# Layer 1 attention: probabilities transposed on TensorE, the weighted sum of 16 heads as one matmul a sequence, output rows in two halves

### What is the reference?

```python
ckv = x @ Wkva
kv_latent, k_rope = (ckv[:, :, :R], ckv[:, :, R:])          # R = 16
kv = (kv_latent @ Wkvb).reshape(b, t, H, NOPE).transpose(0, 2, 1, 3)   # H = 16
...
att = jnp.einsum('bhqd,bhkd->bhqk', q, k) / jnp.sqrt(jnp.float32(D))
att = jnp.where(mask, att, jnp.float32(-jnp.inf))
att = jax.nn.softmax(att, axis=-1)
y = jnp.einsum('bhqk,bhkd->bhqd', att, v)                   # v = kv, padded with zeros
y = y.transpose(0, 2, 1, 3).reshape(b, t, H * D)
return y @ Wo
```

### What was edited?

Instead of VectorE's turn of the probabilities, TensorE transposes them in 128 x 128 tiles into a PSUM bank (`t_ps`, 4 transposes for a group, two groups a step), and ScalarE moves each bank to `p_t`. There the partitions hold 4 heads x 32 keys. The latents are laid out block-diagonally over 4 heads (`lat_bd`, two buffers where `lat_v` had three), so that one matmul a sequence gives all 16 heads: 64 rows out, 128 columns. Even and odd sequences go to the lower and the upper 64 rows. `w_o` grows from two to four matrices, and the output projection works in two 64-row halves that go into the two banks of the input projections; `x_ps` is gone, its bank is that of `t_ps`. In TensorE's list the output projection moves ahead of the block's first input projection, and VectorE's addition into `y_f` (now in two halves) moves to the start of its iteration. The zeroing of `lat_v` goes.

```diff
...
             k_r = sb(ph, "k_r", [P, 2, 2, BLK])
             k_l = sb(ph, "k_l", [P, 2, BLK])
             lat_t = sb(ph, "lat_t", [P, GPB, SEQ, 2, R])
-            lat_v = sb(ph, "lat_v", [P, 3, GPB, SEQ, 4, R])
+            lat_bd = sb(ph, "lat_bd", [P, 2, SPB, HG, R])
             rows = sb(ph, "f_rows", [P, 3, 4 * W])
             stat = sb(ph, "f_stat", [P, 3, 3, PAIR * H1])
-            prob = sb(ph, "f_prob", [P, 2, 4, PAIR, HG, S])
-            o_sb = sb(ph, "f_o_sb", [P, 2, 2, SPB2, PAIR * SEQ, S])
+            p_t = sb(ph, "f_p_t", [P, 2, PAIR, 4, SEQ, S])
+            o_sb = sb(ph, "f_o_sb", [P, 2, SPB // 2, 4, S])
             s_ps = ps(ph, "f_s_ps", [P, 4, BLK])
-            o_ps = ps(ph, "f_o_ps", [P, PAIR * SEQ, 2, S])
-            x_ps = ps(ph, "f_x_ps", [P, BLK])
+            o_ps = ps(ph, "f_o_ps", [P, BLK])
+            t_ps = ps(ph, "f_t_ps", [P, BLK])
             q_ps = [ps(ph, f"q_ps{r}", [P, BLK]) for r in range(2)]
...
                 def project_in(blk, part):
                     if part == 0:
                         after(pe, f_ql, 4 * blk - 2)
+                        after(pe, f_added, 2 * (blk - 2) - 1)
                         pe.matmul(bank(K4)[:], wk[:], tokens(blk), start=True, stop=True).then_inc(f_k4, 1)
                         after(pe, f_ql, 4 * blk)
+                        after(pe, f_added, 2 * (blk - 2))
                         rope(blk, 0, ROPE0)
                     if part == 1:
                         pe.wait_ge(f_kt, blk + 1)
...
                                          skip_group_check=True)
                     ins_.then_inc(f_scored, 1)
 
+                def turn_back(n, gg):
+                    pe.wait_ge(f_scaled, n + 1)
+                    after(pe, f_moved, PAIR * n + gg)
+                    chunks = rows[:, n % 3, :].rearrange("p (m g c) -> p m g c", m=4, g=PAIR)
+                    for m in range(4):
+                        ins_ = pe.transpose(t_ps[:, m * P:(m + 1) * P], chunks[:, m, gg, :], ident)
+                    ins_.then_inc(f_back, 1)
+
                 def weigh(n):
+                    blk = n // SPB2
                     if n % SPB2 == 0:
-                        pe.wait_ge(f_lv, n // SPB2 + 1)
-                    pe.wait_ge(f_back, n + 1)
+                        pe.wait_ge(f_lv, blk + 1)
+                    pe.wait_ge(f_moved, PAIR * (n + 1))
                     after(pe, f_kept, n)
                     for gg in range(PAIR):
-                        g = n % SPB2 * PAIR + gg
                         for s in range(SEQ):
-                            for a in range(2):
-                                for m in range(4):
-                                    heads = prob[:, n % 2, m, gg].rearrange("p (j a) q -> p j a q", a=2)[:, :, a, :]
-                                    ins_ = pe.matmul(o_ps[32 * m:32 * m + 32, gg * SEQ + s],
-                                                     lat_v[:, n // SPB2 % 3, g, s, 2 * a:2 * a + 2], heads,
-                                                     start=(a == 0), stop=(a == 1))
+                            seq = (n % SPB2 * PAIR + gg) * SEQ + s
+                            at = (gg * 2 + s // 2) * P
+                            ins_ = pe.matmul(o_ps[64 * (s % 2):64 * (s % 2) + 64, at:at + P], lat_bd[:, blk % 2, seq],
+                                             p_t[:, n % 2, gg, :, s, :], start=True, stop=True)
                     ins_.then_inc(f_weighed, 1)
 
                 def project_out(blk):
+                    now = min(blk + 3, NBLK)
+                    after(pe, f_ql, 4 * now)
+                    after(pe, f_added, 2 * blk)
                     pe.wait_ge(f_kept, SPB2 * blk + SPB2)
-                    after(pe, f_added, blk)
-                    for j in range(2):
-                        ins_ = pe.matmul(x_ps[:], w_o[:, j, :], o_sb[:, blk % 2, j], start=(j == 0), stop=(j == 1))
+                    for m in range(4):
+                        for e in range(2):
+                            half = slice(64 * e, 64 * e + 64)
+                            ins_ = pe.matmul(bank(e)[:, 0:BLK // 2], w_o[half, m, :], o_sb[half, blk % 2, :, m, :],
+                                             start=(m == 0), stop=(m == 3))
                     ins_.then_inc(f_projected, 1)
 
                 for t in range(F_STEPS):
+                    n = t - F_BACK
+                    if 0 <= t - F_OUT < STEPS and (t - F_OUT) % SPB2 == SPB2 - 1:
+                        project_out((t - F_OUT) // SPB2)
+                    if 0 <= n < STEPS:
+                        turn_back(n, 0)
                     if t < STEPS:
                         project_in(t // SPB2, t % SPB2 * 2)
-                    if 0 <= t - F_OUT < STEPS and (t - F_OUT) % SPB2 == SPB2 - 1:
-                        project_out((t - F_OUT) // SPB2)
                     if 0 <= t - F_SCORE < STEPS:
                         score(t - F_SCORE)
+                    if 0 <= n < STEPS:
+                        turn_back(n, 1)
                     if t < STEPS:
                         project_in(t // SPB2, t % SPB2 * 2 + 1)
-                    if 0 <= t - F_BACK < STEPS:
-                        weigh(t - F_BACK)
+                    if 0 <= n < STEPS:
+                        weigh(n)
 
             @block.scalar
             def _(eng):
...
                     after(act, f_qp, 2 * blk + k - 1)
                     act.activation(q_raw[:, k, :], bank(use)[:], ACT.Copy).then_inc(f_raw, 1)
 
+                def move(n, gg):
+                    act.wait_ge(f_back, PAIR * n + gg + 1)
+                    after(act, f_weighed, n - 1)
+                    act.activation(p_t[:, n % 2, gg].rearrange("p m s q -> p (m s q)"), t_ps[:], ACT.Copy).then_inc(f_moved, 1)
+
                 for t in range(F_STEPS):
                     blk, half = t // SPB2, t // SPB2 % 2
+                    if 0 <= t - F_BACK < STEPS:
+                        move(t - F_BACK, 0)
                     if t < STEPS and t % SPB2 == 1:
                         raw(blk, 0, ROPE1)
                     if 0 <= t - F_SUM < STEPS:
                         n = t - F_SUM
                         act.wait_ge(f_shifted, n + 1)
                         act.activation(rows[:, n % 3, :], rows[:, n % 3, :], ACT.Exp).then_inc(f_exped, 1)
+                    if 0 <= t - F_BACK < STEPS:
+                        move(t - F_BACK, 1)
                     if t < STEPS and t % SPB2 == 0:
                         for m in range(2):
                             act.wait_ge(f_sel, 2 * blk + m + 1)
...
                             for a in range(2):
                                 act.activation(q_l[:, half, :, j, a, :], by_s(bank(LAT0 + j)[:]), ACT.Copy,
                                                scale=c("half")[:, a:a + 1]).then_inc(f_ql, 1)
-                        if blk == 0:
-                            act.wait_ge(f_zero, 1)
-                        after(act, f_weighed, SPB2 * (blk - 2))
-                        for s in range(SEQ):
-                            ins_ = act.activation(lat_v[:, blk % 3, :, s, 0:4:3, :], lat_t[:, :, s, :, :],
-                                                  ACT.Copy, scale=c("quarter")[:, s:s + 1])
+                        after(act, f_weighed, SPB2 * (blk - 1))
+                        for h in range(HG):
+                            ins_ = act.activation(lat_bd[:, blk % 2, :, h, :], lat_t[:].rearrange("p g s a r -> p (g s) a r")[:, :, 0, :],
+                                                  ACT.Copy, scale=c("quarter")[:, h:h + 1])
                         ins_.then_inc(f_lv, 1)
                     if 0 <= t - F_BACK < STEPS:
                         n = t - F_BACK
                         act.wait_ge(f_weighed, n + 1)
                         after(act, f_projected, n // SPB2 - 1)
-                        act.activation(o_sb[:, n // SPB2 % 2, :, n % SPB2].rearrange("p j x q -> p x j q"), o_ps[:],
-                                       ACT.Copy).then_inc(f_kept, 1)
+                        act.activation(o_sb[:, n // SPB2 % 2, 4 * (n % SPB2):4 * (n % SPB2) + 4].rearrange("p x m q -> p (x m q)"),
+                                       o_ps[:], ACT.Copy).then_inc(f_kept, 1)
 
             @block.gpsimd
             def _(eng):
...
                     pool.tensor_tensor(q_a[:, half, :, hg, :], by_s(q_raw[:, k, :]), over_s(c("q_cos")), ALU.mult)
                     pool.tensor_tensor(q_b[:, half, :, hg, :], by_s(q_raw[:, k, :]), over_s(c("q_sin")), ALU.mult).then_inc(f_qp, 1)
 
-                pool.memset(lat_v[:], 0.0).then_inc(f_zero, 1)
                 for t in range(F_STEPS):
                     if t < STEPS and t % SPB2 == 1:
                         turn_queries(t // SPB2, 0)
...
                     v.tensor_tensor(q_a[:, half, :, hg, :], by_s(bank(use)[:]), over_s(c("q_cos")), ALU.mult)
                     v.tensor_tensor(q_b[:, half, :, hg, :], by_s(bank(use)[:]), over_s(c("q_sin")), ALU.mult).then_inc(f_turn, 1)
 
```

(56 more changed lines are left out.)

### What does the profiler show before the change?

How to read it: one execution, slowest core, us unless ns; L and a number is a source line. 1 busy time by engine, 2 the same in 40 slices (tenths; PEclk the granted TensorE clock), 3 DMA queues, 4 the chain that set the end, 5 groups by cost and what they waited for, 6 DMA issues and landing times. The chain is left out here.

```text
span 707.7 us, 24113 instructions
## 1 busy us (share of the span) xinstructions
PE 547.6 (77%) x10211; PEld 307.5 (43%) x10211; DVE 422.8 (60%) x700; ACT 253.7 (36%) x499; POOL 207.0 (29%) x200
## 2 busy tenths in 40 slices
PE   4679923667777479987888988988666549999996
PEld 2266502545555345643454545645541123333332
DVE  4456763867788324442665756655526676777774
ACT  2444306445554234423543443434132202222221
POOL 2000002665666311112663645546332000000000
PEclk9859965799999755559999999999887969999998
DMA  5612000000000022200000000000000000000000
GB/s 167 156 31 76 15 0 2 4 4 4 4 4 5 1 79 84 66 20 1 3 4 4 5 3 4 5 4 4 4 3 0 0 0 5 26 16 15 15 15 30
DMA packets 25391, 15.65 MB, mean 22 GB/s; under 512 B 4785, under 2 KB 23938, under 8 KB 25298
## 3 DMA queue, kind: packets, MB, share of 16 engines
q1 hardware_dynamic: 24050, 12.67, 6.3%
q10 hardware_dynamic: 1248, 1.58, 0.7%
HBM read 7.82 MB, written 2.10 MB: 14 GB/s over the span
## 5 line engine op out<-in xcount | busy, mean ns | idle before, releaser
L1292 POOL TENSOR_TENSOR f_rows<-f_rows,f_stat 128x1024 f32<-128x1024 f32 x32 | 61.2, 1913 | 70.0 <-DVE f_stat L1351 34.3
L1612 ACT ACTIVATE tanh<-g_ps 128x512 f32<-128x512 f32 (+1 forms) x40 | 23.8, 596 | 89.0 <-PE g_ps L1576 69.1
L841 POOL TENSOR_TENSOR d_rows<-d_rows,d_stat 128x1024 f32<-128x1024 f32 (+1 forms) x24 | 39.0, 1624 | 45.9 <-DVE d_stat L905 45.6
L1592 PE MATMUL dn_ps<-hidden,wd 128*128 128x512 f32 (+1 forms) x80 | 45.0, 643 | 1.6 <-DVE hidden L1641 1.6
L911 DVE TENSOR_REDUCE d_stat<-d_s_ps 128x32 f32<-128x1024 f32 (+1 forms) x24 | 25.1, 1045 | 33.4 <-PE d_s_ps L765 33.4
L1630 DVE SCALAR_TENSOR_TENSOR gated<-tanh,g_ps 128x512 f32<-128x512 f32 (+1 forms) x40 | 27.4, 686 | 29.4 <-ACT tanh L1612 29.1
L1219 PE MATMUL f_o_ps<-f_prob,lat_v 128*32 128x64 f32 x2048 | 37.6, 234 | 7.5 <-issue 5.3
L1219 PEld LDWEIGHTS f_o_ps<-f_prob,lat_v 128*32 128x32 f32 x2048 | 34.0, 120 | 19.8 <-issue 17.5
L1349 DVE STREAM_TRANSPOSE f_rows<-f_s_ps 128x1024 f32<-128x1024 f32 x16 | 19.9, 1246 | 29.4 <-PE f_s_ps L1204 29.3
L1142 PE MATMUL q_ps<-yn_f,wq_rope 128*128 128x512 f32 x64 | 35.6, 662 | 0.1
L1576 PE MATMUL g_ps<-yn_f,wg 128*128 (+1 forms) x64 | 33.6, 607 | 1.6 <-PEq L1457 1.6
(11 more groups left out here) (267 smaller groups left out, 1223.8 us busy)
## 6 DMA issues: line engine op xcount, KB each, us to landing
x_in<-in_x_dram SPq DMA_DIRECT2D x8, 256.0 KB, 2.9
x_st<-in_x_dram SPq DMA_DIRECT2D x8, 256.0 KB, 2.8
x_st<-x_f SPq DMA_DIRECT2D x8, 256.0 KB, 2.3
w_st<-w_subj_t SPq DMA_DIRECT2D x32, 64.0 KB, 1.8
out_dram<-total_t SPq DMA_DIRECT2D x8, 256.0 KB, 2.2
con<-shape_constants_dram ACTq DMA_DIRECT2D x1, 863.0 KB, 7.7
wq<-in_L_ffn_Wq_dram ACTq DMA_DIRECT2D x1, 512.0 KB, 6.3
w_subj<-in_L_cond_weight_dram SPq DMA_DIRECT2D x1, 512.0 KB, 5.2
```

The lines of the kernel that those rows point to most:

```text
L841: pool.tensor_tensor(by_key(n), by_key(n), per_head(n, 2), ALU.mult).then_inc(d_scaled, 1)
L1292: return pool.tensor_tensor(r, r, stat[:, n % 3, which, :].unsqueeze(2).to_broadcast([P, PAIR * H1, S]), op)
L1592: pe.matmul(dn_ps[half][:], wd[0:w, p, :], hidden[0:w, r % 2, :], start=(p == 0), stop=(p == PAIRS - 1), skip_group_check=True).then_inc(h ...
```

### What were the times without the change?

| | before |
|---|---|
| time, median of 3 runs | 710.83 us (709.16 to 712.64) |
| the profiled execution's own time | 709.47 us |
| its span | 707.7 us |
| PE busy, share of the span | 547.6 us (77%), 10211 matmuls |
| DVE busy | 422.8 us (60%), 700 instructions |
| ACT busy | 253.7 us (36%), 499 instructions |
| POOL busy | 207.0 us (29%), 200 instructions |
| mean granted TensorE clock | 0.867 of full speed |

### What was predicted before the run?

TensorE's work and new waits were taken to bound the stage: 15 us of boundary waits plus perhaps 1 us for the addition, less 3 us saved and about 2 us of vanishing waits, gave 11 us slower, 721.5 us (712 to 731).

### Faster or slower?

The edit cost 1.5% of the run time.

| | before | after |
|---|---|---|
| time, median | 711.17 us (709.16 to 712.64, 4 runs) | 721.71 us (717.46 to 724.98, 4 runs) |
| the profiled execution's own time, its span | 709.47, 707.7 us | 723.33, 721.5 us |
| attention stage in the trace, first key projection (`wk`) to first gate matmul (`wgate`) | 314.0 to 527.1: 213.0 us | 316.6 to 538.2: 221.7 us |
| rest of the span behind it | 180.6 us | 183.3 us |
| PE busy, matmul records | 547.6 us, 10211 | 558.9 us, 8675 |

The ratio after to before is 1.0147, 95% interval 1.0083 to 1.0210: 10.5 us slower by the medians, with a forecast of 721.5 us. The two traced executions differ by 13.8 us: 2.5 us ahead of the attention stage, 8.6 us in it and 2.7 us behind it.

What follows compares the result with a forecast made beforehand.

Steps and rivals of the forecast that it cites:

- main step: At block boundaries, TensorE idles some 3 us because the output projection, now first, waits for ScalarE's list of copies.
- The wait: TensorE's idle time before the output projection: some 3 us at five block boundaries with inputs following, 15 us in all.
- The four larger copies: ScalarE's latent copies ahead of its copy of o_ps, twice as large: estimated 1.7 us instead of 1.28.
- The tensor work: TensorE's weighted sum at about 0.9 us plus eight transposes at 0.9 us: about 0.2 us saved a step, 3 us over 16.
- row halves of the output projection: The output projection's two 64-row halves were to overlap on TensorE, keeping its 1.8 us.
- The wait of the next projection for the addition: After the output projection, TensorE's next projection waits for VectorE's addition: perhaps 1 us added.
- Waits that vanish: Existing waits in the attention stage that the change removes: about 2 us saved.
- starting point: In the attention stage TensorE runs almost without a break, so its own work and new waits set the time.

### Why the time came out as forecast, and which terms were off

The forecast was 721.5 us and the kernel took 721.71. Its main step holds: TensorE now waits at block boundaries because the output projection stands ahead of the input projections and ScalarE must first finish latent queries, larger latent copies and the copy of the weighted sum. **This wait, 2.70 us at each of six boundaries, is the main cause of the loss**: the wait for that copy grew from 2.7 to 17.8 us in the stage. Moving only the latent copies behind the copy of the weighted sum cut each wait to 1.11 us and gave 708.6 us (the kernel before, on the same chip, 715.3; ratio 0.986, 0.977 to 0.996); putting only the output projection back behind two input projections gave 703.0; both together 699.4, a ratio of 0.977 (0.969 to 0.986). Putting the output projection first in the kernel before, and nothing else, cost 5.4 us (ratio 1.0076, 1.0031 to 1.0120).

That the total came out within 0.3 us is luck: the four runs after the change spread over 7.5 us, and the terms were off and cancelled in part. In the two traces TensorE's idle time in the stage grew from 35.2 to 40.8 us and its busy time from 177.8 to 180.8 us. The terms:

- The wait: forecast 3 us at five boundaries, 15 us. Measured 2.70 us at six, 16.2 us; less what stood there before, the wait for that copy grew by 15 us, as forecast. The sixth, behind the last block's inputs, has no projections left to stand behind but the same copies ahead of it; a wait of 1.28 us stood there before already.
- The four larger copies: estimated 1.7 us, measured 1.71.
- The clock was left out: after 2.70 us of idle time the projection ran at a granted clock of 0.54 to 0.70 in five cases of six, 6.3 us in all. After waits of 1.11 us it ran at 1.00 each time, with nothing else different around it but the place of the copies. Against the kernel before the clock costs less than 6.3 us, since that kernel had half-speed stretches of its own behind gaps: over the stage the granted clock was 0.94 before and 0.93 after.
- The tensor work: a saving of 0.2 us a step was forecast. From start to next start at full clock the weighted sum takes 1.03 us (461.75 to 462.78) and four transposes 0.49 (462.78 to 463.27), together 2.01 us a step where the old sum took 1.92 (442.21 to 444.13): nothing is saved, 0.1 us is added. The row halves of the output projection do overlap, as forecast: 1.93 us where it was 1.81.
- The wait of the next projection for the addition, 1 us in the forecast, does not show among TensorE's waits.
- Waits that vanish were put at 2 us. The turn on VectorE gave back 2.1 us of waiting; new waits for the scaled probabilities and for ScalarE's moves took 5.0 us (2.0 + 1.6 + 1.4), and 1.5 us more for the moves that the profile lists without a releaser.
- The term the forecast missed on the other side: gaps in TensorE's short matmuls that no engine releases, 20.3 us before and 7.1 us after (1.5 us of these are the waits for the moves just named). So its starting point, that TensorE runs almost without a break in this stage, was wrong. The gaps go with the gain of the change without its wait, whose tensor work is almost the same: in the traces the stage of the kernel with both edits is 11.5 us shorter than before, and its gaps 11.8 us (20.3 less 8.5). All but the waits for the moves end 1.2 to 1.6 us after a 16 KB load of instructions has landed, so TensorE most likely waited for its own instructions; 15 of 44 loads were followed by a gap before, 7 of 32 after. Why fewer of them are is not shown. The number of TensorE's instructions alone does not set them: with half the old weighted sum left out 15.7 us remained, and four more sets of mask matmuls raised them from 8.5 to 30.2 us.

Ahead of the stage the traces differ without a cause in the code: it began at 314.0, 317.8 and 320.0 us in three traces of kernels with the same code there. A small part lies behind the stage: the rest of the span was 180.6 and 180.7 us in the two traces with the whole old attention (one with the output projection first) and 183.3 to 184.2 us in five with the new one, though that code is the same. The second stretch of 10 us behind the stage, before and then after the change (busy time and count of PE, PEld, DVE, ACT and POOL, granted clock, DMA share, GB/s):

```profile
537.10:547.10 10.00, 7.74 (x26) 1.72 (x24) 5.25 (x22) 2.86 (x7) 0.00 (x0) 0.88 0.00 0
```

```profile
548.20:558.20 10.00, 7.95 (x21) 1.85 (x20) 4.08 (x18) 2.43 (x5) 0.00 (x0) 0.59 0.00 0
```

The granted clock is 0.88 before and 0.59 after. That the lighter tail of the new attention leaves the clock low is an inference; no run isolated it.

### What carries over to other kernels?

When a change moves work in one engine's list, look at what another engine's list must do first: here ScalarE's copies for a later block stood ahead of the one copy that TensorE waited for, and swapping the two took 1.6 us of waiting from each boundary. Keep independent work between a producer and its consumer on the bottleneck engine; a result that needs a bank of its own can use unused columns of another tile's bank, with the order against that bank's readers made explicit. Price an idle stretch of TensorE as the wait plus the slower work behind it, and read the gaps that have no releaser, beside the loads of the instruction queue, before counting a matmul's form as neutral.

### What did the runs show of the hardware?

TensorE's granted clock fell from 1.00 to 0.54 to 0.70 in the 2.7 to 3.5 us behind idle waits of 2.70 us (half speed, 1.2 GHz, for part of the stretch), five times in six, and never behind the six waits of 1.11 us. Shorter idle times close together were followed by half speed too: in the kernel before, a gap of 1.36 us and a wait of 0.68 us (426.50 to 430.00) stood ahead of a half-speed stretch from 430.25. The Trainium skill, "TensorE: Matmul & The Clock Gate", section "HAM oscillation — how this bites in real kernels", describes waits for DMA between bursts of matmuls after which each burst starts at the half rate. The trace agrees in five cases of six, with up to 3.45 us where 1.93 was possible, for waits on another engine's copies; in four of them the clock fell only 0.3 to 1.1 us into the projection.

Gaps of up to 2.1 us without a releaser stand in runs of short matmuls, at a granted clock of 1.00 in all but two of them, and 100 of 110 in the eight traces end 1.2 to 1.6 us after a load on the instruction queue has landed; the other ten are the waits for ScalarE's moves. The instruction queue loaded 0.72 MB in 44 packets for the 11136 TensorE records (matmuls and weight loads) of the old stage, and 0.52 MB in 32 packets for the 8000 of the new one, 65 bytes a record in both. The Trainium skill, "Runtime: NRT & Kernel Launch", section "Instruction fetch mechanics", has engines stream their instructions in such blocks and calls the cost mostly hidden. The size of the blocks agrees (16 KB). That the cost is mostly hidden does not fit this stage before the change, where gaps that end behind such loads came to 20.4 us of 213.0. That the gaps are loads that came late is read from these times alone; no run changed the loads alone, and the sum of the gaps did not follow the number of blocks.
